# A fused attention and expert block: the loop over tokens gets one more pipeline stage, and TensorE gets ten extra products a turn

## The edit

The turns become 15. Turn k now does the attention of chunk k, the second norm's application and the router of chunk k-1, the experts of chunk k-2 and the sum of chunk k-3. `z2T` and the weights `wf` get two buffers, since two chunks of each are in use. On TensorE `occupied(n)` issues n products of the bf16 identity with itself, 512 columns wide, into the bank that the transposes use (bank 0) at a time when it holds nothing that is needed: four before the second transposes, six before the attention's sum. All four projections of a chunk are now in one turn.

```diff
-            for k in range(NCH + 2):
+            for k in range(NCH + 3):
...
-        z2T = sb("z2T", [P, CH, P])
+        z2T = sb("z2T", [P, 2, CH, P])
...
+            def occupied(n):
+
+                for _ in range(n):
+                    mm(PS[:, 0, :], identb[:, :], identb[:, :].unsqueeze(1).to_broadcast([P, 4, P]), True, True)
...
             def turn(k):      # TensorE
-                now, ex_, n1 = has(k, 0, NCH - 1), has(k, 1, NCH), has(k, 0, NCH - 4)
+                now, rt_, ex_, n1 = has(k, 0, NCH - 1), has(k, 1, NCH), has(k, 2, NCH + 1), has(k, 0, NCH - 4)
                 if ex_:
-                    pe.wait_ge(z2T_ready, k)
-                    if k > 1:
-                        pe.wait_ge(h_saved, (k - 1) * NE)
-                    hidden(k - 1, 0)
-                if has(k, 1, NCH - 3):
-                    project(k + 2, (2, 3))
+                    if k > 2:
+                        pe.wait_ge(h_saved, (k - 2) * NE)
+                    hidden(k - 2, 0)
+                    experts(k - 2, 0)
+                if rt_:
+                    pe.wait_ge(zT_ready, min(k + 3, NCH))
+                    occupied(4)
+                    transpose2(k - 1)
                 if ex_:
+                    experts(k - 2, 1)
+                    turned(k - 2, 0)
+                if rt_:
                     logits(k - 1)
-                    experts(k - 1, 0)
-                    experts(k - 1, 1)
-                    turned(k - 1, 0)
+                if ex_:
+                    turned(k - 2, 1)
+                    experts(k - 2, 2)
                 if now:
+                    occupied(6)
                     add_values(k)
-                if ex_:
-                    turned(k - 1, 1)
                 if n1:
                     transpose1(k + 3)
-                    project(k + 3, (0, 1))
+                    project(k + 3, range(CH))
                 if ex_:
-                    experts(k - 1, 2)
-                if now:
-                    transpose2(k)
-                if ex_:
-                    turned(k - 1, 2)
-                    experts(k - 1, 3)
-                    turned(k - 1, 3)
+                    turned(k - 2, 2)
+                    experts(k - 2, 3)
+                    turned(k - 2, 3)
...
             def turn(k):      # VectorE
+                now, rt_, ex_ = has(k, 0, NCH - 1), has(k, 1, NCH), has(k, 2, NCH + 1)
                 if now:
                     scores(k)
...
                 if now:
                     attend(k)
-                if has(k, 2, NCH + 1):
-                    combine(k - 2)
-                if ex_:
+                if rt_:
+                    top2(k - 1)
+                if ex_:
+                    weigh(k - 2, 0)
+                if has(k, 3, NCH + 2):
+                    combine(k - 3)
+                if rt_:
                     chosen()
+                if ex_:
+                    weigh(k - 2, 1)
+                if rt_:
                     weights(k - 1)
-                    weigh(k - 1, 0)
-                    weigh(k - 1, 1)
                 if now:
                     stats2(k)
+                if ex_:
+                    weigh(k - 2, 2)
```

More of the change, by code:

```diff
@@ L225, in build @@
         se2 = sb("se2", [P, CH, NE])
-        wf = sb("wf", [P, CH, NE])
+        wf = sb("wf", [P, 2, CH, NE])
         hT = late(NHT, CH, P)
@@ L513, in turn @@
                     logit_products(pool, k, ND - 1).then_inc(sp_ready, 1)
-                if has(k, 2, NCH + 1):
-                    summed(k - 2)
+                if has(k, 3, NCH + 2):
+                    summed(k - 3)
                 if has(k, 0, NCH - 4):
@@ L674, in turn @@
             def turn(k):
-                now, ex_, n1 = has(k, 0, NCH - 1), has(k, 1, NCH), has(k, 0, NCH - 4)
+                now, rt_, ex_, n1 = has(k, 0, NCH - 1), has(k, 1, NCH), has(k, 2, NCH + 1), has(k, 0, NCH - 4)
                 if ex_:
-                    gelu(k - 1, 0)
-                    gelu(k - 1, 1)
-                if has(k, 1, NCH - 3):
-                    save_uv(k + 2, (2, 3))
+                    gelu(k - 2, 0)
+                    gelu(k - 2, 1)
+                if rt_:
+                    z2_(k - 1)
                 if ex_:
-                    gelu(k - 1, 2)
+                    gelu(k - 2, 2)
+                    gelu(k - 2, 3)
                 if now:
@@ L686, in turn @@
                 if ex_:
-                    gelu(k - 1, 3)
-                    save_y2T(k - 1, 0)
+                    save_y2T(k - 2, 0)
+                if rt_:
+                    act.wait_ge(z2tp_done, k)
+                    act.copy(z2T[:, (k - 1) % 2, :, :], PS[:, 0, :].rearrange("p (t n) -> p t n", t=CH)).then_inc(z2T_ready, 1)
+                if ex_:
+                    gelu(k - 2, 4)
+                    gelu(k - 2, 5)
+                    save_y2T(k - 2, 1)
+                if rt_:
                     act.wait_ge(dm_ready, k)
                     act.activation(th[:, :], dm[:, :], ACT.Tanh, scale=0.5).then_inc(th_ready, 1)
-                    gelu(k - 1, 4)
-                    gelu(k - 1, 5)
-                    save_y2T(k - 1, 1)
                 if n1:
                     z1_(k + 3)
+                if ex_:
+                    gelu(k - 2, 6)
+                    gelu(k - 2, 7)
+                    save_y2T(k - 2, 2)
+                if n1:
                     save_zT(k + 3)
-                    save_uv(k + 3, (0, 1))
-                if now:
-                    z2_(k)
+                    save_uv(k + 3, range(CH))
                 if ex_:
[L701 to L706, removed]
-                if ex_:
-                    save_y2T(k - 1, 3)
+                    save_y2T(k - 2, 3)
             norm1(0)
@@ L882, in _ @@
                 text(g, text_steps(g))
+            def occupied(n):
+                for _ in range(n):
+                    mm(PS[:, 0, :], identb[:, :], identb[:, :].unsqueeze(1).to_broadcast([P, 4, P]), True, True)
             def transpose1(n):
                 pe.wait_ge(zs_ready, n + 1)
-                if not (isinstance(n, int) and n < 4):
+                if n >= 4:
                     pe.wait_ge(z2T_ready, n - 3)
@@ L904, in transpose2 @@
                 pe.wait_ge(z2s_ready, k + 1)
+                pe.wait_ge(zT_ready, min(k + 4, NCH))
                 for t in range(CH):
@@ L909, in logits @@
             def logits(k):
-                if not (isinstance(k, int) and k == 0):
-                    pe.wait_ge(lg_used, k)
+                pe.wait_ge(z2T_ready, k + 1)
                 for t in range(CH):
                     o = PS[:, 6, LOG + NE * t:LOG + NE * t + NE]
-                    i = mm(o, z2T[0:D, t, :], wrg[0:D, :], True, True)
+                    i = mm(o, z2T[0:D, k % 2, t, :], wrg[0:D, :], True, True)
                 i.then_inc(lg_done, 1)
@@ L922, in hidden @@
                     i = mm(PS[:, 2 + s, :], w1g[p, HID * e:HID * e + HID],
-                           z2T[p, :, :].rearrange("p t n -> p (t n)"), True, True)
+                           z2T[p, k % 2, :, :].rearrange("p t n -> p (t n)"), True, True)
                 i.then_inc(h_done, 1)
@@ L948, in add_values @@
                 o = PS[:, 6, 0:CH * D].rearrange("p (t d) -> p t d", d=D)
+                if k > 0:
+                    pe.wait_ge(lg_used, k)
                 for i in range(ND):
@@ L1175, in scores @@
                     t = own.add(dve.tensor_reduce(lg[:, :, KW * i:KW * i + KW], products(i), AX.X, ALU.add))
-                    if i < ND - 1 and k > 1:
-                        weigh(k - 2, 2 + i)
+                    if i == 0 and k > 2:
+                        weigh(k - 3, 3)
                 after(t)
@@ L1249, in weights @@
                 after(t)
-                t = own.add(dve.tensor_tensor(wf[:, :, :], se1[:, :, :], se2[:, :, :], ALU.add))
+                t = own.add(dve.tensor_tensor(wf[:, k % 2, :, :], se1[:, :, :], se2[:, :, :], ALU.add))
                 after(t)
@@ L1257, in weigh @@
                     dve.wait_ge(ysum_done, k)
-                w = ap_of(wf[:, 0:1, 2 * q:2 * q + 1], [[NE, CH], [1, 2], [0, D]])
+                w = ap_of(wf[:, k % 2, 0:1, 2 * q:2 * q + 1], [[NE, CH], [1, 2], [0, D]])
                 split = lambda v: v.rearrange("p (t e d) -> p t e d", t=CH, e=2)
@@ L1282, in turn @@
             def turn(k):
-                now, ex_ = has(k, 0, NCH - 1), has(k, 1, NCH)
+                now, rt_, ex_ = has(k, 0, NCH - 1), has(k, 1, NCH), has(k, 2, NCH + 1)
                 if now:
                     scores(k)
[L1286 to L1290, removed]
+                elif k > 2:
+                    weigh(k - 3, 3)
                 if has(k, 0, NCH - 4):
```

## The program it belongs to

```python
h = image_tokens(x, tok_W, tok_b)                      # wavelet maps, resized, one product
h = concatenate([h, text_tokens(x_txt, ...)], axis=1)  # 64 x 96 x 64
h = h + attn(layernorm(h), Wqkv, Wproj, bproj)
h = h + ffn(layernorm(h), gamma, beta, Wr, br, W1, b1, W2, b2)

# attn: three dilations i; windows of three tokens at dilation d along the 96 tokens
logits = einsum('bnc,bnkc->bnk', q, kw) * scale
outs.append(einsum('bnk,bnkc->bnc', softmax(logits), vw))
return mean(outs) @ Wproj + bproj

# ffn: top 2 of 8 experts, all eight are computed and weighted
logits = einsum('bsd,de->bse', xn, Wr) + br
top_vals, top_idx = top_k(logits, 2)
for e in range(8):
    y = y + (gelu(xn @ W1[e] + b1[e]) @ W2[e] + b2[e]) * w_full[..., e, None]
```

## Baseline

| | before |
|---|---|
| median of 3 runs | 528.58 us (528.43 to 529.78) |
| profiled execution, its own time | 529.79 us |
| its span | 528.0 us |
| granted TensorE clock, mean | 0.812 |
| busy: TensorE / VectorE / ScalarE / GpSimd | 392.5 / 266.1 / 195.3 / 213.9 us |
| chain that ended last, shares | TensorE 54%, ScalarE 13%, GpSimd 12%, VectorE 11% |

### One profiled run, no edit

The page is one execution under the profiler, slowest core; times in us unless marked ns, Lnnn a source line. Parts: engine busy times, 40 slices in busy tenths (PEclk is TensorE's granted clock), DMA queues, the critical chain, the costliest instruction groups (busy, mean ns, idle before and its releaser), DMA issues.

```text
span 528.0 us, 7170 instructions
## 1 busy us (share of the span) xinstructions
PE 392.5 (74%) x2484; PEld 243.8 (46%) x2484; DVE 266.1 (50%) x860; ACT 195.3 (37%) x406; POOL 213.9 (41%) x254
## 2 busy tenths in 40 slices
PE   3998977886743656787878779696969695959692
PEld 3988376776641233434344444243525252525240
DVE  1132045557441455557574837593847464746331
ACT  0202302323214426544444444454535443333341
POOL 6601004453634344535354542555354533434223
PEclk9999999889755577969696957896969797777868
DMA  7600431230000000000000000000000000000000
GB/s 253 177 0 1 154 151 77 104 124 1 2 0 1 0 0 1 1 1 11 0 11 1 10 2 10 1 11 0 10 2 10 0 12 1 8 2 2 10 11 10
DMA packets 7943, 15.60 MB, mean 30 GB/s; under 512 B 4004, under 2 KB 6052, under 8 KB 7396
## 3 DMA queue, kind: packets, MB, share of 16 engines
q1 hardware_dynamic: 5698, 14.59, 8.2%
q10 hardware_dynamic: 1698, 0.43, 0.4%
q0 software_dynamic: 512, 0.13, 0.2%
HBM read 13.51 MB, written 1.64 MB: 29 GB/s over the span
## 4 chain that ended last, share of the span: by engine, by line
PE 54%; ACT 13%; POOL 12%; DVE 11%; issue 8%; DMA 1%; SPq 0%; POOLq 0%; DVEq 0%; ACTq 0%
PE PS L726 45%; PE PS L943 7%; POOL rt L444 4%; ACT img L664 3%; ACT img L672 3%; ACT img L651 3%; POOL r L478 3%; POOL nm L475 2%; POOL rt L442 2%; DVE st L1214 1%; DVE reg L1096 1%; DVE ss L1113 1%; DMA img<-in_img 1%; DVE hall L1211 1%; DVE mm L1217 1%
## 5 line engine op out<-in xcount | busy, mean ns | idle before, releaser
L664 ACT ACTIVATE img<-PS,b 128x512 f32<-128x512 f32 x96 | 61.6, 680 | 61.4 <-PE PS L726 61.4
L1260 DVE TENSOR_TENSOR img<-PS,wf 128x512 f32<-128x512 f32 x48 | 33.2, 691 | 87.3 <-PE PS L943 86.1
L726 PE MATMUL PS<-z2T,w1g 64*128 64x512 f32 x192 | 70.3, 797 | 4.5 <-ACT img L664 3.9
L726 PE MATMUL PS<-img,w 128*64 128x512 f32 x192 | 65.0, 762 | 0.0
L943 PE MATMUL PS<-ident,img 128*128 128x128 f32 x192 | 40.5, 348 | 19.6 <-ACT img L672 19.6
L726 PE MATMUL PS<-img,ident 128*128 128x256 f32 x216 | 51.2, 391 | 4.6 <-DVE img L360 4.5
L943 PEld LDWEIGHTS PS<-ident,img 128*128 128x128 f32 x192 | 27.2, 174 | 55.0 <-ACT img L672 44.1
L475 POOL TENSOR_SCALAR nm<-mm 128x4 f32<-128x4 f32 x24 | 11.4, 477 | 98.4 <-DVE mm L1217 70.9
L726 PEld LDWEIGHTS PS<-img,ident 128*128 128x128 f32 x216 | 41.2, 197 | 12.1 <-issue 5.6
L672 ACT ACTIVATE img<-PS,b2c 128x512 f32<-128x512 f32 x48 | 32.8, 684 | 32.7 <-PE PS L726 32.7
L906 PE MATMUL PS<-ident,img 128*128 128x128 f32 x48 | 11.1, 373 | 43.2 <-ACT img L651 43.2
(11 more groups left out here) (161 smaller groups left out, 712.6 us busy)
## 6 DMA issues: line engine op xcount, KB each, us to landing
img<-in_img SPq DMA_DIRECT2D x4, 1024.0 KB, 8.8
ids<-idrows SPq DMA_DIRECT2D x4, 960.0 KB, 4.5
zall<-idrows SPq DMA_DIRECT2D x4, 960.0 KB, 5.9
out<-hall SPq DMA_DIRECT2D x24, 64.0 KB, 2.0
w<-in_w SPq DMA_DIRECT2D x3, 256.0 KB
idg<-in_ids,tok POOLq DMA_INDIRECT x16
wqkvT<-in_wqkvT ACTq DMA_DIRECT2D x1, 144.0 KB
wbd<-in_wemb ACTq DMA_DIRECT2D x8, 2.0 KB
```

Source lines behind the costliest of these rows:

```text
L664: act.activation(hT[:, e % NHT, :, :], PS[:, 2 + e % 2, :].rearrange("p (t n) -> p t n", t=CH), ACT.Gelu, bias=b1[:, e:e + 1]).then_inc(h_ ...
L726: return pe.matmul(out, lhsT, rhs, start=start, stop=stop, skip_group_check=True)
L1260: dve.tensor_tensor(split(ybuf[:, q, :]), split(PS[:, 4 + q % 2, :]), w, ALU.mult).then_inc(y_saved, 1)
```

## Forecast, written ahead of the run

TensorE was taken to bound the loop, with one wait a turn: 26.9 - 3.4 (wait) - 4.6 (clock) + 2.7 (products) = 21.6 us. With the loop's ends that made 474 us, range 456 to 498.

## Timing with the edit

The kernel now needs 5.2% less time.

The changed kernel takes 502.1 us (median of 4 runs, 499.0 to 504.23) against 529.18 us before: a ratio of 0.9484, 95% interval 0.9426 to 0.9541. The profiled execution took 499.0 us, its span is 497.2 us and its mean granted clock 0.927. That is 27 us less than before and 28 us more than the 474 us forecast.

A forecast was written before the change was run, and what follows sets the result against it.

The forecast's parts named there:

- Faster at all: Whole kernel: forecast faster than before with chance 0.94, the same 0.02, slower 0.04.
- the wait goes off the path: 3.4 us a turn: TensorE's 3.43 us wait for the second norm's output each turn moves behind an older chunk's experts, saving 3.4 us.
- the next limit: VectorE, 17 us busy a turn, comes close behind TensorE through its order scores, attention, addition, second norm; no turns under 19 us.
- The 9 us at half speed shrink by at most 4.6 us: TensorE in the loop: some 9 us a turn go at half clock; if the clock stays up, at most 4.6 us saved.
- The products: Ten added 512-column passes on TensorE, about 0.27 us each: at most 2.7 us a turn, partly in waiting time.
- The sum: One loop turn: 26.9 - 3.4 - 4.6 + 2.7 = 21.6 us.
- The ends of the loop: Start 194.9 us, one attention-only turn about 18 us, last addition near 429 us, then a tail of about 44 us.
- Clock lost in spite of the products: TensorE's work, near 20 us a turn, mostly at half speed: 30 us a turn, about 560 us; chance of slower 0.04.

## Afterwards

### Why the prediction was right in the direction and wrong in the size

The main cause of the gain is TensorE's clock: the changed loop hardly lets it fall (1.00 in every 30 us from 220 to 460 us but one of 0.94), and the full clock is worth 3.4 us of the 26.9 us that a turn took. The gain is smaller than forecast mainly because taking the old wait off the path freed no time: in its place stands a ring of waits between VectorE and TensorE, and about 0.7 us behind that TensorE's own row of work, so that a turn is 24.75 us long and not 21.6 us. Two kernels show the clock's share from opposite sides. With the extra pipeline stage and none of the products the time was 489.73 us, with turns of 23.55 us at a clock of 1.00. Without the stage, with fourteen products in TensorE's old wait, it was 489.94 us, with turns of 23.54 us at the same clock. The change has both, takes 502.1 us, and its turns are 24.75 us long.

- **Faster at all: right.** The forecast was that TensorE bounds the loop, stands still for the second norm once a turn and then runs at half speed. The profile after shows the wait gone and the clock at 1.00; 502.1 us against 529.18 us.
- **The step that failed: "the wait goes off the path: 3.4 us a turn".** The wait did go, its time did not. The kernel without the stage, which still has the second norm on its chain, needs 23.54 us a turn when fourteen products hold the clock up; the kernel with the stage and no products needs 23.55 us, so the stage gave nothing beyond the clock. The new order is a ring. The eight experts go in four pairs, and VectorE multiplies each pair's output by the router's weights (its weighting): VectorE's third weighting, which the change moved out of the next scores to stand ahead of them, waits for TensorE's third transposed pair (2.29 us of waiting a turn), and TensorE's third expert pair waits for VectorE's first weighting (0.65 us); in the ring VectorE's first score product also takes 2.42 us instead of 0.95, as GpSimd's runs beside it. With the weighting moved back into the scores the time went from 502.1 to 495.05 us at turns of 24.03 us, in which TensorE's row and ScalarE's steps between took over, and without the products as well to 483.19 us at turns of 22.60 us: with the ring broken the stage takes 0.9 us off the 23.54 us, still far from 3.4 us. The forecast named VectorE as the next limit by its busy time (17 us a turn) and so put it under 21.6 us. What binds the changed kernel is the way once around both engines, and no sum of busy times shows that.
- **The clock: right in kind, too large.** "The 9 us at half speed shrink by at most 4.6 us": 3.4 us came (26.9 to 23.5 us with the fourteen products and no stage). The 9 us held waits, too, which a faster TensorE does not shorten: in the kernel before, from 388 to 396 us, TensorE was busy for 6.5 of 8 us, all at half clock.
- **The products: a price, and smaller than set.** 2.7 us a turn was put as the most; a product takes 0.245 us (six in 1.47 us) and the ten cost 24.75 - 23.55 = 1.2 us a turn and 502.1 - 489.7 = 12.4 us in all. The forecast counted them as a price without asking whether the clock needs them. With the stage it does not: 1.00 in every 30 us stretch from 220 to 400 us without them. Fourteen of them in the old wait do what the stage as built does, so only one of the two was needed.
- **The sum.** Forecast for a turn, old turn less wait less slow clock plus products: 26.9 - 3.4 - 4.6 + 2.7 = 21.6 us. Measured: 26.9 - 0 - 3.4 + 1.2 = 24.7 us. The ends of the loop were close: the last addition to the end of the span took 497.2 - 455.5 = 41.7 us where 44 us were forecast, the start came 3 us earlier than assumed. The last of the attention's twelve additions was forecast near 429 us and came at 455.5 us, 26.5 us late, and that is nearly the whole miss of 28 us.
- **Clock lost in spite of the products, which the forecast named as the strongest way to a slower kernel:** it did not happen in the change. It did happen with ten products in the old wait and no stage, where the clock fell to 0.73 in one stretch of 30 us, and even that kernel took 501.59 us.

The Trainium skill, "TensorE: Matmul & The Clock Gate", section "HAM oscillation — how this bites in real kernels", says that a loop whose waits let the clock fall pays for it in every pass. The traces agree: the granted clock was 0.74 to 0.84 in stretches of 30 us of the loop before, and 1.00 in most with the stage alone or with fourteen products alone, 40 us between them.

What stays open: which of ScalarE's order and TensorE's row holds the kernel with the weighting moved and without products at 22.60 us a turn, where the forecast's sum without its 2.7 us of products would have been 18.9 us. No run took one of the two away alone.

### What to carry to other kernels

When an engine waits and then runs at a slow clock, don't add the two prices as if both could be had: first measure the kernel with the wait filled by idle work, which gives the clock's share alone, and build the new stage only for what is left over. A stage that takes a wait off the path helps as far as the next ring allows; follow the chain once around all engines in the new order, a wait of each for the other, instead of comparing busy times. Work that only keeps an engine's clock up belongs where the engine would wait anyway, and is to be taken out again once the wait is gone.

### What the runs showed of the hardware

Filling a wait with products that no one reads was worth as much as the pipeline stage that removes it, as that stage was built: fourteen passes of 512 columns, 3.20 us a turn, brought the time from 530.15 to 489.94 us, and the stage with no products took 489.73 us. Ten passes (2.33 us) in the kernel without the stage left a wait in the same place, and the clock fell in some turns and not in others of the same run, with turns from 23.5 to 27.6 us. The length of that wait alone does not tell them apart: it was 0.88 us in a turn that kept its clock and 0.88 us again, from 342.07 us, in a turn in which the clock was 0.50 from 346 us.

Two elementwise products on VectorE and GpSimd did not share their time. In the kernel after, GpSimd's score product ran alongside VectorE's first one in nine turns, here in one of them:

```profile
336.46 1.81 POOL L356 TENSOR_TENSOR img<-reg,zall 128x768 f32<-128x768 f32 x1
336.67 2.42 DVE L356 TENSOR_TENSOR img<-reg,zall 128x768 f32<-128x768 f32 x1
```

GpSimd's ended at 338.27 us and VectorE's at 339.09 us, 0.82 us later, though VectorE's needs 0.95 us alone: by these times it hardly moved before the other was done. The Trainium skill, "SBUF — State Buffer", section "SBUF: two separate sides", describes this as an exclusive lock on the ports that the two engines share, held for a whole instruction; the trace agrees. What was not foreseen is that moving GpSimd's product away gave back little more than a third of the extra time (1.87 us instead of 2.42), since the next instruction in GpSimd's row took its place.
